# Layer-1 blocks three steps later, and a reworked end of the last piece, in a recommendation-tower kernel

## The chip, the cores and the metric

The program runs on one core of one Trainium2 chip. The metric is device time in microseconds (us): the median of 3 runs. Beside it stands one execution taken by the hardware profiler, from which all rows below come. Its span runs from the first to the last instruction of the program.

## The reference

For 1024 samples, 40 tables give a row of 16 floats each: `e` is 1024 x 40 x 16. Three layers follow, each an outer product of the running x with e, contracted by a kernel of 128 outputs, with a sum over the 16 columns kept for the last MLP:

```python
for k in (k0, k1, k2):
    x = jnp.einsum('bhd,bmd,ohm->bod', x, x0, k)
    outputs.append(jnp.sum(x, axis=-1))
...
h = jnp.concatenate([z, dense_ctx], axis=1)          # 3*128 + 16 columns
h = jnp.maximum(h @ W_top1 + b_top1, 0.0)            # 512
h = jnp.maximum(h @ W_top2 + b_top2, 0.0)            # 256
y = h @ W_top3                                       # 1
```

All in float32. Layer 3 needs only its sum over the columns, so it can be done on sums.

## The kernel before, in words

**Tiling.** The samples are cut into 8 tiles of 128, a tile into 4 groups of 32, a group into 4 chunks of 8. Group S is number `4*T + g`; chunk K is number `4*S + c`. Tile 0 and tile 7 are written out; tiles 1 to 6 are one hardware loop (`all_tiles`, `Fori(1, TILES - 1)`), so each engine jumps back five times, at the starts of groups 8, 12, 16, 20 and 24.

**Order of work.** Every engine walks through the same list of 40 steps a group, ten a chunk (`in_steps`). At a step it does first its `others` (the extra jobs whose number is that step), then its part of the step's bank. Engines are tied by semaphores only, so one may be several steps ahead.

**PE (TensorE).** Each step is one PSUM bank of layer 2 (`bank`, L745 to L752): three matmuls of 128x512 over a ring of five banks `Y`. The banks of even steps are scaled by ACT (ScalarE, `bank_work`, L590, four instructions) and added by POOL (GpSimd, L375 and L379); those of odd steps belong to the chunk before and are taken by DVE (VectorE, `fold`, L465, four instructions). A bank of the ring is written again five steps later. So the bank of step 6 waits for the fold that DVE does at step 1 (`wait_dve_bank(K - 1, 0)`), and the banks of steps 16, 26 and 36 for those of steps 11, 21 and 31.

PE's other jobs in a group: seven blocks of layer 1 for the next group (`add_block`, L659, at the steps of `BLOCK_AT`), each on a product that DVE has made; `make_G` (L671) at steps 6, 16, 26 and 36; `prep` at 20; ten `z3_part` (L683) of layer 3.

**DVE's other jobs.** The products of layer 1 (`product`, L429, 120x512, two inputs in SBUF) stand at the steps of `PRODUCT_AT`: those of blocks 1 and 2 both at step 1, ahead of the fold of step 1; blocks 3 and 4 at 11; 5 and 6 at 21; block 0 a group ahead at 31. `sum_x2` (L449) opens each chunk. `x_low` stands at 36 and `sum_z1` at 38; ACT's `x_high`, which waits for all seven blocks, stands at 34. The very first group uses lists of its own (`BLOCK_LATE`).

**SP's queue.** It issues in order: the stores and loads of the group after next, then `load_shifts` for blocks 0 to 3, each waiting for PE's use of that block (`prod_used`), then `load_blocks`, which waits for ACT's copy at step 22, then the loads for blocks 4 to 6.

**The end.** The MLP is done in five pieces; four of them (28 outputs) run beside tile 7 or just behind it. Of the last piece (`BESIDE + k`, k from 0 to 6, samples 896 to 1023) the parts of W1 that need only layer 1 and the dense columns are done early (`dense_begin`). Then come the last `make_G`, the 40 `z3_part`, a copy of z3 by ACT, and seven outputs in series: four of W1 (`dense_output`, k below 4, L723 with z2 and L724 with z3), two of W2 (L728, which waits for all four activations), one of W3 (L733, which waits for both). All seven activations are ACT's (`activate`, L570 to L574).

Of the kernel before, what the change touches and what calls it, by code (L numbers as in the profile page):

```python
# [12 lines left out]
TILES = B // TILE_B  # L13
# [3 lines left out]
ALL_GROUPS, ALL_CHUNKS = TILES * GROUPS, TILES * TILE_CHUNKS  # L17
# [27 lines left out]
PIECES = ((0, 256), (256, 512), (512, 768), (768, 896), (896, 1024))  # L45
OUTPUTS = 7
# [3 lines left out]
BESIDE = OUTPUTS * (len(PIECES) - 1)  # L50
# [5 lines left out]

AHEAD_AT = 31
PRODUCT_AT = [None, 1, 1, 11, 11, 21, 21]
BLOCK_AT = [2, 5, 8, 15, 18, 25, 28]
X_HIGH, X_LOW, SUM_Z1 = 34, 36, 38  # L60

PRODUCT_LATE = [13, 16, 19, 22, 25, 28, 31]
# [13 lines left out]
COPY_Z2 = 20  # L76
DENSE_FIRST = 4

LATE = 2
DENSE_AT = ([5 * n for n in range(DENSE_FIRST)]  # L80
            + [66 + 4 * n for n in range(BESIDE - LATE - DENSE_FIRST)])


def build(nc, ids, offs, table, ident_in, mask_in, k0a_in, k0b_in, k1_in, k2_in, w1_in, wide_hbm,
          b1_in, w2_in, b2_in, w3_in, out):
    f32, f32r, i32 = mybir.dt.float32, mybir.dt.float32r, mybir.dt.int32
    ALU, ACT, AX = mybir.AluOpType, mybir.ActivationFunctionType, mybir.AxisListType
    ctx = ExitStack()
    with ctx:
        def sb(name, shape, dt=f32, align=32):  # L90
            return ctx.enter_context(nc.sbuf_tensor(name, shape, dt, align_bytes=align))

        def sem(name):
            return ctx.enter_context(nc.semaphore(name))
# [5 lines left out]
        ident = sb("ident", [128, 128])  # L100
# [5 lines left out]
        b1 = sb("b1", [128, 4])  # L106
        b2 = sb("b2", [128, 2])
        w1 = sb("w1", [128, 3, 512])
        w2 = sb("w2", [128, 4, 256])
        w3 = sb("w3", [128, 2])  # L110
# [9 lines left out]
        dense, w1d = wide[:, 0:B], wide[:, B:B + 512]  # L120
# [11 lines left out]
        z1 = sb("z1", [H, B])  # L132
        z2 = sb("z2", [H, B])
        z3 = sb("z3", [H, B])
        h1 = sb("h1", [128, 4, PIECE])
        h2 = sb("h2", [128, 2, PIECE])
# [7 lines left out]
        def bank(name):  # L144
            return ctx.enter_context(nc.psum_tensor(name, [128, 512], f32))

        Y = [bank(f"Y{i}") for i in range(RING)]
        pP, pX1, pG = bank("pP"), bank("pX1"), bank("pG")
# [5 lines left out]
        idx_in, consts_in, w0_in, k1_loaded, tail_in = map(  # L154
            sem, ("idx_in", "consts_in", "w0_in", "k1_loaded", "tail_in"))
# [21 lines left out]
        z1_ready = sem("z1_ready")  # L177
# [8 lines left out]
        z2_ready = sem("z2_ready")  # L186
        z3_ps = sem("z3_ps")
        z3_ready = sem("z3_ready")
        mlp_ps = sem("mlp_ps")
        mlp_act = sem("mlp_act")  # L190
        stored = sem("stored")

        block = ctx.enter_context(nc.Block())

        def tail_bank(n):


            w = PIECES[-1][1] - PIECES[-1][0]
            return (pX1, Y[1], Y[3], Y[0], Y[2], Y[4], pP)[n - BESIDE][:, 0:w]
# [37 lines left out]
        def _(sp):  # L237
# [99 lines left out]
            all_tiles(sp, tile)  # L337

            sp.wait_ge(tail_in, 96)
            sp.wait_ge(mlp_act, OUTPUTS * len(PIECES))  # L340
            sp.dma_start(out.rearrange("b one -> one b"), y).then_inc(stored, 16)
            sp.wait_ge(stored, 16)

# [65 lines left out]
        def _(dve):  # L409
# [35 lines left out]
            def sum_x2(K, t):  # L445
                dve.wait_ge(stt_done, STTS * (K + 1))
                if due(K - 1):
                    dve.wait_ge(g_ps, K - 1)
                dve.tensor_reduce(x2[:, t % 2, :],  # L449
                                  acc[:, t % ACCS, :, :].rearrange("p a h -> p h a"),  # L450
                                  AX.X, ALU.add).then_inc(x2_ready, 1)
# [61 lines left out]
                fold(ALL_CHUNKS - 1, TILE_CHUNKS - 1, d, 2 * d + 1)  # L513
            sum_x2(ALL_CHUNKS - 1, TILE_CHUNKS - 1)

        @block.scalar
        def _(act):
            act.preload_act_table(ACT.Relu)
# [42 lines left out]
            def activate(n):  # L561
                piece, k = divmod(n, OUTPUTS)
                lo, hi = PIECES[piece]
                w = hi - lo
                ps = pP[:, 0:w] if n < BESIDE else tail_bank(n)
                if n == 0:
                    act.wait_ge(tail_in, 96)
                act.wait_ge(mlp_ps, n + 1)
                if k < 4:
                    a = act.activation(h1[:, k, 0:w], ps, ACT.Relu, bias=b1[:, k:k + 1])  # L570
                elif k < 6:
                    a = act.activation(h2[:, k - 4, 0:w], ps, ACT.Relu, bias=b2[:, k - 4:k - 3])
                else:
                    a = act.activation(y[:, lo:hi], ps[0:1, :], ACT.Copy)  # L574
                a.then_inc(mlp_act, 1)
# [53 lines left out]
            activate(BESIDE - 1)  # L629
            copy_z2(TILES - 1)  # L630
            copy_z3(TILES - 1, pG)
            for n in range(BESIDE, OUTPUTS * len(PIECES)):
                activate(n)

        @block.tensor
        def _(pe):
# [25 lines left out]
            def make_G(K, T, t, prepared=None):  # L662
                g, c = divmod(t, CHUNKS)
                pe.wait_ge(x2_ready, K + 1)
                if prepared is not None:
                    pe.wait_ge(eT_ready, prepared)
                if c == 0:
                    pe.wait_ge(eBlk_in[g % 2], 16 * CHUNK_B * fills(T, g))
                if due(K):
                    pe.wait_ge(g_copied, K)  # L670
                pe.matmul(pG[:, 0:GCOLS], x2[:, t % 2, :],  # L671
                          eBlk[:, g % 2, c, :, :].rearrange("n b m -> n (b m)"), start=True,
                          stop=True).then_inc(g_ps, 1)
# [14 lines left out]

            def dense_begin(n):
                k = n - BESIDE  # L690
                if k == 0:
                    pe.wait_ge(z1_ready, ALL_GROUPS)
                else:
                    pe.wait_ge(stt_done, STTS * (ALL_CHUNKS - 1) + BANK_M * k)
                b, o = slice(*PIECES[-1]), slice(k * 128, (k + 1) * 128)
                ps = tail_bank(n)
                pe.matmul(ps, w1[:, 0, o], z1[:, b], start=True, stop=False)
                pe.matmul(ps, w1d[:, o], dense[:, b], start=False, stop=False)

            def dense_output(n):  # L700
                piece, k = divmod(n, OUTPUTS)
                lo, hi = PIECES[piece]
                b, w = slice(lo, hi), hi - lo
                ps = pP[:, 0:w] if n < BESIDE else tail_bank(n)
                if n == 0:
                    pe.wait_ge(tail_in, 96)
                    pe.wait_ge(wide_ready, 2)
                    pe.wait_ge(z3_ready, TILES - 2)
                if n == DENSE_FIRST:
                    pe.wait_ge(z3_ready, TILES - 1)  # L710
                if 0 < n < BESIDE:
                    pe.wait_ge(mlp_act, n)
                if k == 0:
                    tiles = -(-hi // TILE_B)
                    pe.wait_ge(z1_ready, tiles * GROUPS)
                    pe.wait_ge(z2_ready, tiles)
                    pe.wait_ge(z3_ready, tiles)
                if k < 4:
                    o = slice(k * 128, (k + 1) * 128)
                    if n < BESIDE:  # L720
                        pe.matmul(ps, w1[:, 0, o], z1[:, b], start=True, stop=False)  # L721
                        pe.matmul(ps, w1d[:, o], dense[:, b], start=False, stop=False)
                    pe.matmul(ps, w1[:, 1, o], z2[:, b], start=False, stop=False)  # L723
                    a = pe.matmul(ps, w1[:, 2, o], z3[:, b], start=False, stop=True)  # L724
                elif k < 6:
                    pe.wait_ge(mlp_act, OUTPUTS * piece + 4)
                    for i in range(4):
                        a = pe.matmul(ps, w2[:, i, (k - 4) * 128:(k - 3) * 128], h1[:, i, 0:w],  # L728
                                      start=i == 0, stop=i == 3)
                else:  # L730
                    pe.wait_ge(mlp_act, OUTPUTS * piece + 6)
                    for i in range(2):
                        a = pe.matmul(ps[0:1, :], w3[:, i:i + 1], h2[:, i, 0:w],  # L733
                                      start=i == 0, stop=i == 1)
                a.then_inc(mlp_ps, 1)

            def wait_act_bank(K, a):
                if due(ABANKS * K + a + 1):
# [15 lines left out]
            def group(T, g, nxt, zero, last):  # L754
# [38 lines left out]
                if nxt:  # L793
                    others.append((PREP, lambda: prep(T, g + 1)))
                    for j, at in enumerate(BLOCK_LATE if is_late(T, g) else BLOCK_AT):
                        others.append((at, lambda j=j: add_block(T, g + 1, j)))
# [24 lines left out]
            for d in range(DBANKS):  # L821
                i = 2 * d + 1
# [4 lines left out]
                else:  # L827
                    wait_dve_bank(K - 1, d)
                bank(i, (GROUPS - 1) % 2, CHUNKS - 1, ABANKS + d).then_inc(y_dve, 1)
            for n in range(4):  # L830
                dense_begin(BESIDE + n)
            dense_output(BESIDE - 2)
            make_G(K, TILES - 1, TILE_CHUNKS - 1)
            dense_output(BESIDE - 1)
            for m in range(M):
                z3_part(TILES - 1, m, pG)
            for n in range(BESIDE, OUTPUTS * len(PIECES)):
                dense_output(n)


def _constants():
# [57 lines left out]
```

## Time and profile before

| | us |
|---|---|
| median of 3 runs | 1332.68 |
| lowest, highest | 1331.91, 1334.24 |
| the profiled execution's own time | 1336.12 |
| its span | 1334.0 |
| PE busy | 1286.6 (96%) |
| DVE busy | 1036.2 (78%) |
| POOL busy | 995.3 (75%) |
| ACT busy | 813.3 (61%) |
| mean granted clock of TensorE | 0.997 of full |

A row of the timeline reads: start, duration, engine, line, operation, output<-inputs, shapes, count, and in brackets how long the engine had sat idle and what ended that. A float32 `pe.matmul` shows as two records, one in the f32r form (k1, wide) as one. Records overlap, since matmuls are pipelined; the chain of waits shows them start to start. A row that covers several instructions (x4) gives their total.

### The profile page before, as it was taken

The numbers are of one execution on the slowest core, as the hardware profiler recorded it, in microseconds if no ns is written. First come the engines' busy times: TensorE is split into PE (matmuls) and PEld (weight loads), VectorE is DVE, ScalarE is ACT, GpSimd is POOL, SyncE is SP. The second block draws the span as 40 slices with busy tenths as digits, with TensorE's granted clock in tenths as the row PEclk, the third lists the DMA queues.
The fourth block names the chain that finished last, engine by engine and source line by source line (L and its number), as shares of the span: only waits on it lengthen the run. The fifth ranks groups of instructions, "written<-read, shape, count | busy, mean of one in ns | idle before, by whom it ended". The sixth has DMA issues, their size and how long they took to land.

```text
span 1334.0 us, 25971 instructions
## 1 busy us (share of the span) xinstructions
PE 1286.6 (96%) x5536; PEld 974.9 (73%) x5536; DVE 1036.2 (78%) x2983; ACT 813.3 (61%) x2806; POOL 995.3 (75%) x867
## 2 busy tenths in 40 slices
PE   2899999999999999999999999999999999999998
PEld 1577777777677776777777777777767777777787
DVE  3688888877878878888787788888788787666563
ACT  2566666666666665666666666666666666655562
POOL 7889888877787887777787778788777777754441
PEclk9999999999999999999999999999999999999999
DMA  6363222222222222122122222212222221210000
GB/s 192 82 193 105 58 55 60 68 71 59 60 69 49 53 68 70 48 68 67 39 64 69 70 48 69 65 39 65 70 64 54 68 55 46 66 47 23 3 1 1
DMA packets 136351, 84.12 MB, mean 63 GB/s; under 512 B 94175, under 2 KB 104671, under 8 KB 135968
## 3 DMA queue, kind: packets, MB, share of 16 engines
q1 hardware_dynamic: 125984, 80.28, 20.9%
q0 software_dynamic: 10240, 2.64, 2.6%
q14 instruction: 108, 0.88, 0.2%
q8 instruction: 19, 0.31, 0.1%
HBM read 76.31 MB, written 3.94 MB: 60 GB/s over the span
## 4 chain that ended last, share of the span: by engine, by line
PE 86%; DVE 6%; issue 4%; POOL 2%; DMA 1%; ACT 1%; DVEq 0%; SPq 0%; ACTq 0%; POOLq 0%
PE Y L750 20%; PE Y L752 19%; PE Y L751 19%; PE pX L659 13%; PE pG L671 5%; PE pP L683 4%; DVE acc L465 4%; DVE prod L429 2%; POOL acc L379 1%; POOL rows L347 1%; PE pP L728 1%; PE pG L683 1%; ACT scaled L590 1%; PE pP L723 0%; PE pP L721 0%
## 5 line engine op out<-in xcount | busy, mean ns | idle before, releaser
L590 ACT ACTIVATE scaled<-Y,eT 128x128 f32<-128x128 f32 x2560 | 731.3, 372 | 466.7 <-PE Y L752 449.1
L465 DVE SCALAR_TENSOR_TENSOR acc<-Y,eT,acc 128x128 f32<-128x128 f32 x2560 | 702.6, 342 | 236.1 <-PE Y L752 227.7
L750 PE MATMUL Y<-k1H,xH 128*128 128x512 f32 x1280 | 635.2, 496 | 4.7 <-DVE acc L465 2.3
L379 POOL TENSOR_TENSOR acc<-acc,scaled 128x512 f32<-128x512 f32 x384 | 498.6, 1299 | 146.0 <-ACT scaled L590 135.9
L752 PE MATMUL Y<-k1H,xL 128*128 128x512 f32 x1280 | 503.1, 393 | 0.0
L751 PE MATMUL Y<-k1L,xH 128*128 128x512 f32 x1280 | 501.6, 392 | 0.0
L347 POOL DMA_INDIRECT rows<-in_table,idx x300 | 299.4, 998 | 50.1 <-issue 23.0
L750 PEld LDWEIGHTS Y<-k1H,xH 128*128 128x128 f32 x1280 | 241.6, 189 | 96.6 <-issue 47.7
L751 PEld LDWEIGHTS Y<-k1L,xH 128*128 128x128 f32 x1280 | 242.6, 190 | 86.4 <-issue 51.7
L752 PEld LDWEIGHTS Y<-k1H,xL 128*128 128x128 f32 x1280 | 240.3, 188 | 56.1
L375 POOL TENSOR_TENSOR acc<-scaled 128x512 f32<-128x512 f32 x128 | 166.4, 1300 | 106.3 <-ACT scaled L590 105.7
L659 PE MATMUL pX<-prod,w 120*128 120x512 f32 x448 | 230.4, 597 | 10.6 <-DVE prod L429 10.6
L429 DVE TENSOR_TENSOR prod<-prod,eRep 120x512 f32<-120x512 f32 x224 | 170.0, 791 | 8.6 <-DMA prod<-e 8.6
L449 DVE TENSOR_REDUCE x<-acc 128x128 f32<-128x512 f32 x128 | 138.1, 1079 | 14.5 <-issue 9.7
L683 PEld LDWEIGHTS pP<-G,k 128*128 128x128 f32 x560 | 105.4, 188 | 28.9
L659 PEld LDWEIGHTS pX<-prod,w 120*128 120x128 f32 x448 | 83.2, 190 | 34.7 <-DVE prod L429 14.6
L683 PE MATMUL pP<-G,k 128*128 (+1 forms) x560 | 107.0, 272 | 0.0
L671 PE MATMUL pG<-eBlk,x 128*128 128x328 f32 x256 | 92.0, 441 | 1.7 <-DVE x L449 1.6
L546 ACT ACTIVATE G<-pG 128x328 f32 (+1 forms) x128 | 59.1, 462 | 4.7 <-PE pG L671 4.7
L671 PEld LDWEIGHTS pG<-eBlk,x 128*128 128x128 f32 x256 | 48.2, 189 | 13.1 <-DVE x L449 2.3
L811 PE MATMUL pP<-ident 128*128 128x128 f32 x16 | 3.8, 429 | 26.4 <-DMA eRep<-e 26.4
L347 POOL DMA_INDIRECT rows<-in_table,idx_all x20 | 24.4, 1221 | 6.1 <-issue 5.8
(64 smaller groups left out, 278.4 us busy)
## 6 DMA issues: line engine op xcount, KB each, us to landing
prod<-e SPq DMA_DIRECT2D x224, 240.0 KB
eRep<-e SPq DMA_DIRECT2D x32, 240.0 KB
rows<-in_table,idx POOLq DMA_INDIRECT x300
eBlk<-eT SPq DMA_DIRECT2D x256, 10.0 KB
e<-rows SPq DMA_DIRECT2D x192, 20.0 KB
G<-in_k SPq DMA_DIRECT2D x1, 2560.0 KB, 10.8
mixed<-e SPq DMA_DIRECT2D x64, 40.0 KB
k<-in_k SPq DMA_DIRECT2D x1, 2560.0 KB, 9.5
```

The lines of the kernel that those rows point to most:

```text
L347: pool.indirect_dma_start(rows[:, half, q, :], None, table, bass.IndirectOffsetOnAxis(which, 0)).then_inc(gathered[half], 16)
L375: pool.tensor_tensor(total, scaled[:, 0, :], scaled[:, 1, :], ALU.add).then_inc(add_done, 1)
L379: pool.tensor_tensor(total, total, scaled[:, i, :], ALU.add).then_inc(add_done, 1)
L429: dve.tensor_tensor(prod[:, j, :], prod[:, j, :], eRep[:, g % 2, :], ALU.mult).then_inc(prod_ready, 1)
L465: dve.scalar_tensor_tensor(total, Y[s % RING][:, q * H:(q + 1) * H], eT[:, g % 2, c, m:m + 1], total, ALU.mult, ALU.add).then_inc(stt_done, 1)
L590: o = act.activation(scaled[:, a, q * H:(q + 1) * H], Y[s % RING][:, q * H:(q + 1) * H], ACT.Copy, scale=eT[:, g % 2, c, m:m + 1])
L659: pe.matmul(pX1[:, :], w0[:, j, :], prod[:, j, :], start=j == 0, stop=j == BLOCKS - 1).then_inc(prod_used, 1)
L671: pe.matmul(pG[:, 0:GCOLS], x2[:, t % 2, :], eBlk[:, g % 2, c, :, :].rearrange("n b m -> n (b m)"), start=True, stop=True).then_inc(g_ps, 1)
L683: a = pe.matmul(bank[:, 0:TILE_B], k2[:, m, :], G[:, bass.ds(T % 2, 1), m, :].rearrange("h one b -> h (one b)"), start=m == 0, stop=m == M ...
L750: pe.matmul(y_, xH[:, half, x], k1H[:, w], start=True, stop=False)
L751: pe.matmul(y_, xH[:, half, x], k1L[:, w], start=False, stop=False)
L752: return pe.matmul(y_, xL[:, half, x], k1H[:, w], start=False, stop=True)
```

## The change

The blocks of layer 1 move on PE from steps 2, 5, 8, 15, 18, 25, 28 to 2, 8, 11, 18, 21, 28, 31; DVE's products stay where they were.

At the end, `dense_begin(BESIDE)`, which writes `pX1`, moves behind the others; between it and them stand `dense_output(BESIDE - 2)` and six spare products of the identity with itself, written to `pX1` and used by nobody. The last piece's seven outputs become `dense_end`: the z2 part of all four W1 outputs first, then the z3 part of all four, then W2 input by input (each of the four activations is used for both W2 outputs as soon as it is there), then W3 likewise. DVE takes the activations of k = 1, 3 and 5, ACT those of k = 0, 2, 4 and 6.

```diff
-BLOCK_AT = [2, 5, 8, 15, 18, 25, 28]
+BLOCK_AT = [2, 8, 11, 18, 21, 28, 31]
...
-LATE = 2
+LATE, IDLE = 2, 6
...
         @block.vector
...
             sum_x2(ALL_CHUNKS - 1, TILE_CHUNKS - 1)
+            w = PIECES[-1][1] - PIECES[-1][0]
+            dve.wait_ge(tail_in, 96)
+            for k in (1, 3, 5):
+                dve.wait_ge(mlp_ps, BESIDE + k + 1)
+                to, bias = (h1[:, k, 0:w], b1[:, k:k + 1]) if k < 4 else (
+                    h2[:, k - 4, 0:w], b2[:, k - 4:k - 3])
+                dve.tensor_scalar(to, tail_bank(BESIDE + k), bias, 0.0, ALU.add,
+                                  ALU.max).then_inc(mlp_dve, 1)
...
         @block.scalar
...
-            for n in range(BESIDE, OUTPUTS * len(PIECES)):
-                activate(n)
+            for k in range(0, OUTPUTS, 2):
+                activate(BESIDE + k)
...
         @block.tensor
...
+            def dense_end():
+                pe.wait_ge(z2_ready, TILES)
+                for k in range(4):
+                    pe.matmul(tail_bank(BESIDE + k), w1[:, 1, k * 128:(k + 1) * 128], z2[:, b],
+                              start=False, stop=False)
+                pe.wait_ge(z3_ready, TILES)
+                for k in range(4):
+                    pe.matmul(tail_bank(BESIDE + k), w1[:, 2, k * 128:(k + 1) * 128], z3[:, b],
+                              start=False, stop=True).then_inc(mlp_ps, 1)
+                for i in range(4):
+                    if i % 2:
+                        pe.wait_ge(mlp_dve, i // 2 + 1)
+                    else:
+                        pe.wait_ge(mlp_act, BESIDE + i // 2 + 1)
+                    for k in range(2):
+                        a = pe.matmul(tail_bank(BESIDE + 4 + k), w2[:, i, k * 128:(k + 1) * 128],
+                                      h1[:, i, 0:w], start=i == 0, stop=i == 3)
+                        if i == 3:
+                            a.then_inc(mlp_ps, 1)
+                ps = tail_bank(BESIDE + 6)[0:1, :]
+                pe.wait_ge(mlp_act, BESIDE + 3)
+                pe.matmul(ps, w3[:, 0:1], h2[:, 0, 0:w], start=True, stop=False)
+                pe.wait_ge(mlp_dve, 3)
+                pe.matmul(ps, w3[:, 1:2], h2[:, 1, 0:w], start=False, stop=True
+                          ).then_inc(mlp_ps, 1)
...
-            for n in range(4):
-                dense_begin(BESIDE + n)
+            pe.wait_ge(z1_ready, ALL_GROUPS)
+            dense_begin(BESIDE + 1)
+            dense_begin(BESIDE + 2)
             dense_output(BESIDE - 2)
+            dense_begin(BESIDE + 3)
+            for i in range(IDLE):
+                pe.matmul(pX1[:, 0:128], ident[:, :], ident[:, :], start=True, stop=True)
+            dense_begin(BESIDE)
             make_G(K, TILES - 1, TILE_CHUNKS - 1)
             dense_output(BESIDE - 1)
             for m in range(M):
                 z3_part(TILES - 1, m, pG)
-            for n in range(BESIDE, OUTPUTS * len(PIECES)):
-                dense_output(n)
+            dense_end()
```

SP's last store waits for `mlp_act` at `BESIDE + 4` instead of 35, as ACT makes four of the last seven outputs.

## Rows read from the trace of the kernel before

**Rows 1.** PE's waits between 60 and 1300 us: total, times, longest.
```profile
PE pX L659 <- DVE prod L429: 8.4, 7, 2.4
PE Y L750 <- DVE acc L465: 2.3, 6, 0.8
```

**Rows 2.** Timeline of DVE and PE behind the jump to group 16.
```profile
657.17 1.05 DVE L449 TENSOR_REDUCE x<-acc 128x128 f32<-128x512 f32 x1 [1.86 <-issue]
658.14 2.35 DVE L429 TENSOR_TENSOR prod<-prod,eRep 120x512 f32<-120x512 f32 x2
660.42 4.21 DVE L465 SCALAR_TENSOR_TENSOR acc<-Y,eT,acc 128x128 f32<-128x128 f32 x16
...
658.88 1.13 PE L659 MATMUL pX<-prod,w 120*128 120x512 f32 x2 [0.99 <-DVE prod L429]
661.59 0.50 PE L750 MATMUL Y<-k1H,xH 128*128 128x512 f32 x1 [0.33 <-DVE acc L465]
```

**Rows 3.** Chain of waits: start, start-to-start time, of a bank's matmul, block, make_G.
```profile
1247.30 0.86 PE pX L659 x2
1248.16 0.23 PE Y L750
...
1248.86 0.55 PE pG L671 x2
```

**Rows 4.** Timeline at step 37 of group 15, ahead of that jump.
```profile
651.83 0.40 PE L752 MATMUL Y<-k1H,xL 128*128 128x512 f32 x1
652.50 1.18 DVE L465 SCALAR_TENSOR_TENSOR acc<-Y,eT,acc 128x128 f32<-128x128 f32 x4
```

**Rows 5.** Timeline at steps 1 and 6 of group 17 (no jump).
```profile
697.09 3.01 DVE L465 SCALAR_TENSOR_TENSOR acc<-Y,eT,acc 128x128 f32<-128x128 f32 x11
699.25 0.65 PE L750 MATMUL Y<-k1H,xH 128*128 128x512 f32 x1
```

**Rows 6.** Timeline behind the jumps to groups 12, 16 (POOL) and 24.
```profile
499.06 1.05 DVE L449 TENSOR_REDUCE x<-acc 128x128 f32<-128x512 f32 x1 [1.96 <-issue]
500.03 3.64 DVE L429 TENSOR_TENSOR prod<-prod,eRep 120x512 f32<-120x512 f32 x2
500.17 1.27 POOL L375 TENSOR_TENSOR acc<-scaled 128x512 f32<-128x512 f32 x1
502.05 1.50 PE L659 MATMUL pX<-prod,w 120*128 120x512 f32 x2 [2.38 <-DVE prod L429]
505.25 1.04 PE L750 MATMUL Y<-k1H,xH 128*128 128x512 f32 x1
...
658.39 1.55 POOL L375 TENSOR_TENSOR acc<-scaled 128x512 f32<-128x512 f32 x1
...
968.95 1.05 DVE L449 TENSOR_REDUCE x<-acc 128x128 f32<-128x512 f32 x1 [2.00 <-issue]
971.92 1.13 PE L659 MATMUL pX<-prod,w 120*128 120x512 f32 x2 [2.39 <-DVE prod L429]
974.63 0.50 PE L750 MATMUL Y<-k1H,xH 128*128 128x512 f32 x1 [0.33 <-DVE acc L465]
```

**Rows 7.** Windows with the clock below full (column before the DMA share).
```profile
502.70:506.10 3.40, 3.40 (x8) 2.14 (x7) 3.40 (x11) 0.00 (x0) 1.02 (x2) 0.50 0.35 36
1315.00:1318.40 3.40, 3.40 (x19) 3.40 (x18) 0.00 (x0) 0.31 (x1) 0.00 (x0) 0.51 0.00 0
```

**Rows 8.** Timeline of the end.
```profile
1313.33 0.82 PE L671 MATMUL pG<-eBlk,x 128*128 128x328 f32 x2 [1.62 <-DVE x L449]
1314.68 10.83 PE L683 MATMUL pG<-G,k 128*128 128x128 f32 x80
1325.55 0.28 ACT L558 ACTIVATE z<-pG 128x128 f32<-128x128 f32 x1 [10.23 <-PE pG L683]
1330.96 0.60 PE L733 MATMUL pP<-h,w 128*1 128x128 f32 x4 [0.46 <-ACT h L572]
```

More of the change, by code:

```diff
@@ L190, in build @@
         mlp_act = sem("mlp_act")
+        mlp_dve = sem("mlp_dve")
         stored = sem("stored")
@@ L339, in _ @@
             sp.wait_ge(tail_in, 96)
-            sp.wait_ge(mlp_act, OUTPUTS * len(PIECES))
+            sp.wait_ge(mlp_act, BESIDE + 4)
             sp.dma_start(out.rearrange("b one -> one b"), y).then_inc(stored, 16)
@@ L690, in dense_begin @@
                 k = n - BESIDE
-                if k == 0:
-                    pe.wait_ge(z1_ready, ALL_GROUPS)
-                else:
+                if k:
                     pe.wait_ge(stt_done, STTS * (ALL_CHUNKS - 1) + BANK_M * k)
@@ L703, in dense_output @@
                 b, w = slice(lo, hi), hi - lo
-                ps = pP[:, 0:w] if n < BESIDE else tail_bank(n)
+                ps = pP[:, 0:w]
                 if n == 0:
@@ L710, in dense_output @@
                     pe.wait_ge(z3_ready, TILES - 1)
-                if 0 < n < BESIDE:
+                if n > 0:
                     pe.wait_ge(mlp_act, n)
@@ L719, in dense_output @@
                     o = slice(k * 128, (k + 1) * 128)
-                    if n < BESIDE:
-                        pe.matmul(ps, w1[:, 0, o], z1[:, b], start=True, stop=False)
-                        pe.matmul(ps, w1d[:, o], dense[:, b], start=False, stop=False)
+                    pe.matmul(ps, w1[:, 0, o], z1[:, b], start=True, stop=False)
+                    pe.matmul(ps, w1d[:, o], dense[:, b], start=False, stop=False)
                     pe.matmul(ps, w1[:, 1, o], z2[:, b], start=False, stop=False)
@@ L725, in dense_output @@
                 elif k < 6:
-                    pe.wait_ge(mlp_act, OUTPUTS * piece + 4)
                     for i in range(4):
@@ L730, in dense_output @@
                 else:
-                    pe.wait_ge(mlp_act, OUTPUTS * piece + 6)
                     for i in range(2):
@@ L735, in dense_output @@
                 a.then_inc(mlp_ps, 1)
+            def dense_end():
+                b = slice(*PIECES[-1])
+                w = PIECES[-1][1] - PIECES[-1][0]
+                pe.wait_ge(z2_ready, TILES)
[22 more added lines that the diff above has]
+                          ).then_inc(mlp_ps, 1)
             def wait_act_bank(K, a):
```

## The prediction

> **What bounds the kernel now.** I read the page first (shares of busy time), then PE's waits, then the timeline around each of those waits, then the chain of waits, and last the windows for the clock. PE is busy for 96% of the span, and between 60 and 1300 us all that it waits for are 8.4 us for products ahead of the blocks of layer 1 and 2.3 us for folds ahead of banks [rows 1]. So the kernel is bound by PE's own work; a moved job is worth only what it does to those 10.7 us, to TensorE's clock, and to the end, where PE has nothing beside the last piece.
>
> The waits are not spread: the long ones lie behind the five jumps of the loop (groups 8, 12, 16, 20, 24). The rows show why. DVE's first instruction behind the jump starts 1.86 us after its last one ("issue": it waited for nothing that the profile shows). Then come sum_x2, the products of blocks 1 and 2 and the fold of step 1. PE, who is ahead, stands at step 5 for 0.99 us (block 1 wants its product), does the block and the bank of step 5, and stands again for 0.33 us at the bank of step 6, which wants that fold: it ends at 660.42 + 4.21/4 = 661.47, and the bank starts at 661.59 [rows 2]. Two different waits, and the second ends last.
>
> Behind the jumps to groups 12 and 24 it is worse: PE idles 2.38 and 2.39 us. There the two products took 3.64 us instead of 2.35; in group 12 POOL's add starts 0.14 us behind DVE's product and both run at once, in group 16 the add starts 0.25 us behind (658.39 against 658.14) and the first product goes through undisturbed [rows 2, 6]. After the idle of 2.38 us TensorE's clock is granted at 0.50 (1.2 of its 2.4 GHz) over 502.7 to 506.1; after that of 2.39 us the matmul lengths stay the usual ones (1.13 for the block against 1.50) [rows 6, 7].
>
> **The blocks three steps later, ordinary groups: nothing.** A block costs 0.86 us on PE, start to start [rows 3]. Seven are removed and seven added per group. With the new list PE is one block early at steps 5 to 10, 15 to 20 and 25 to 30, level at the others. PE's bank of step 6 then comes 0.86 us earlier against DVE's fold of step 1. In group 17 that fold ends at 697.09 + 3 x 0.27 + 0.28 = 698.2 and the bank starts at 699.25: 1.05 of slack, 0.2 after the shift [rows 5]; the least of all groups of the loop without a jump. At steps 16 and 26 the folds themselves come earlier, as DVE has caught up with PE at steps 9 and 19 and gets those banks one block earlier. So no wait appears; bounds 0 and +0.1 us per group. DVE's products all precede the new steps by more than before. ACT's copy at step 34 waits for block 6, now at step 31: three steps of about 0.69 (three matmuls of 0.23 [rows 3]) are left, cost nothing. SP's loads wait for the blocks: that of block 3 now for step 18, still ahead of the wait for step 22 that stands behind it in the queue; that of block 6 for step 31, and behind it stand the next group's stores, which wait for gathers that end later; each load is wanted some 30 steps on. POOL's queue waits for stores of a group earlier. I take nothing for all of these; if a transfer did come late, it would show as a product waiting for a DMA, and PE would lose what is beyond 0.2.
>
> **The same, behind the jumps: the wait changes its name.** Block 1 is no longer at step 5, so the 0.99 us go. But the bank of step 6 still wants the fold, and DVE's order is the same. PE's bank starts when the fold lets it, with one block fewer done: +0.86, which has to be done at step 8. What could pay it back: DVE reaches the jump earlier. Its last wait for PE is the bank of step 29, now delivered one block earlier; but from step 31 on the banks come as before, and at step 37 DVE is only 652.50 - (651.83 + 0.40) = 0.27 us behind the bank [rows 4], of which I take 0.13 as the bare hand-over between the two engines (0.12 from the fold's end at 661.47 to PE's start at 661.59 [rows 2]). So DVE gains 0.14 and not 0.86. Per jump: +0.86 - 0.14 = +0.72.
>
> These 0.14 us do something else. The first product starts 0.14 us earlier, 0.24 to 0.42 ahead of POOL's add at all five jumps, the distance at which it was not slowed. From DVE's last instruction ahead of the jump (start of sum_x2 minus its idle) to the bank of step 6: 661.59 - 655.31 = 6.28 in group 16, 505.25 - 497.10 = 8.15 in group 12 (plus 0.4 lost in the rest of the slow stretch, half of 505.25 to 506.1), 974.63 - 966.95 = 7.68 in group 24 [rows 2, 6, 7]. All become 6.14. So group 12 gains 8.55 - 6.14 - 0.86 = 1.55, group 24 gains 0.68, and the three others (groups 8 and 20 look like 16) lose 3 x 0.72 = 2.16. Sum -0.1, bounds +3.6 (nothing won by the two) and -2.2 (nothing lost by the three).
>
> The Trainium skill, "SBUF — State Buffer", section "SBUF: two separate sides", has it that of a DVE operation with two SBUF inputs and a GpSimd operation the one that "starts first gets the pair for the whole instruction" and the other waits. By that rule group 12's product, first by 0.14 us in the rows, would not have been slowed; the two products took 3.64 us, so the order of the recorded starts did not decide. By the rule alone the 0.14 us would win nothing, and this term would be +3.6 in place of -0.1; I go by the rows.
>
> **The clock.** The new idle is one piece: PE ends bank 4 at 657.89 (658.88 - 0.99), does the bank of step 5 (0.69) and make_G (0.55) [rows 3] until 659.13, and waits until 661.45: 2.3 us, at five places. Idles so long in this trace: 2.38 (clock fell) and 2.39 (it did not); at the end 1.62, and it fell too [rows 6 to 8]. Such a stretch costs 3.4 us at half the clock, 1.7 us of work [rows 7], and here PE's work is what everybody waits for, so nothing covers it (in group 12 of before half of it lay beside the fold that was late anyway). Bounds 0 and 5 x 1.7 = 8.5; I take half of the places, 2.5 x 1.7 = +4.2.
>
> **The end.** (a) After 1.62 us of idle ahead of the last make_G the clock is at 0.51 over 1315.0 to 1318.4, inside the chain of 80 z3 matmuls [rows 7, 8]: 3.4 x 0.49 = 1.7 us. The same matmuls stand there as before in another order, and twelve records more, the six spare products, at (10.83 - 1.7) / 80 = 0.114 each 1.4 us. PE's other work ends at 1313.33 - 1.62 = 1311.7, one dense_begin (0.35) of it now last; so the spare products run from 1311.35 to 1312.7 and that dense_begin until 1313.1, and the idle ahead of 1313.33 is 0.2 us. DVE's folds set 1313.33, so the spare products hide; at half clock they would take 2.8 and cost about 1. I take -1.7; bounds -1.9 and +1.0. (b) From the end of the chain, T = 1325.51, to W3's start, 1330.96, is 5.45 us [rows 8]. New: eight z2 records run into the copy of z3, T + 0.75; the z3 parts end at T + 1.14, 1.36, 1.59, 1.81 (0.23 a pair, 0.27 for the last record's own length); ACT (0.37, the length of its other activations) has the first at T + 1.55, DVE and ACT the others by 1.75, 2.0 and 2.2, while PE takes W2's 16 records from T + 1.6 on without a gap, 16 x 0.114 and the tail: T + 3.3 and 3.6; the two halves of h2 at T + 3.75 and 3.95; W3's second half starts at T + 4.0 and its two records end at T + 4.4 against 1330.96 + 0.60 = T + 6.05. Gain 1.6; with the hand-overs that I can't see, -1.5. For DVE's operation on 128x128 from PSUM, which before has not in this form, the nearest rows are its fold instructions (4.21 / 16 = 0.26) and above it sum_x2 (1.05) [rows 2]: bounds 0.26 and 1.05, I take 0.35. At 1.05 the gain is 0.5. Nothing is queued behind DVE's new waits; SP waits for the same last activation.
>
> **Sum.** -0.1 + 4.2 - 1.7 - 1.5 = +0.9 us. The profiled execution took 1336.12, 3.4 above the median of 1332.68; I carry the difference over and not the level: 1333.6 us. About 0.2% (2.7 us) is what a measurement can tell from no change.
>
> **Rivals.** *The clock falls at four or five jumps* (slower): one mechanism, the single idle of 2.3 us at the bank of step 6, which decides once the clock follows it at more than three of the five places; for it speaks that the 1.62 at the end was enough, against it the 2.39 that was not. -3.3 + 6.8 or 8.5 = +3.5 to +5.2: 1336.2 to 1337.9. Chance 0.22. *The clock holds, or falls once* (faster): -3.3 to -1.6, 1329.4 to 1331.1; 0.22, of which half without any fall. *DVE is early by the whole 0.86*, if the hand-over at step 37 doesn't hold it back: another 0.72 x 5 = 3.6, idles of 1.6 and hardly a fall, 1326; the 0.27 in [rows 4] speaks against it; 0.06. *The slack of 0.2 us at step 6 isn't there* and the ordinary groups wait too: 20 x 0.2 = +4 on top, 1337.6; 0.05. My forecast, two or three falls: 0.45.
>
> **Chances and range.** Faster by over 0.2%: the case without a fall (0.12), the early DVE (0.06) and a little of the forecast's lower edge: 0.2. Slower by over 0.2%: 0.22 + 0.05 and a little of its upper edge: 0.3. Within: 0.5. The range reaches from the case without a fall to that with four: 1329.3 to 1337.5.
>
> **What would show it.** In PE's waits the name L659 <- DVE prod L429 goes from the loop, and Y L750 <- DVE acc L465 grows from 2.3 to some 12 us, five of them 2.2 to 2.5 us long, behind the jumps; DVE's "issue" stays near 1.9. If those are below 1.5 us, my 0.14 is wrong; if product and add no longer overlap at all, the faster rival holds. The clock falls two or three times in the loop and not in the last chain, whose 80 records take 9.1 us instead of 10.83. From the end of that chain to the end of W3: 4.4 to 4.6 us instead of 6.05. A wait L429 <- DMA would show the loads late.

## The result: 14 us slower

| | before | after |
|---|---|---|
| median, us | 1332.13 | 1345.99 |
| lowest to highest | 1330.18 to 1334.24 | 1339.82 to 1348.31 |
| span of the profiled execution | 1334.0 | 1345.4 |

Both medians are over six runs. The medians differ by 13.9 us; the ratio is 1.0094 (12.5 us), 95% interval 1.0067 to 1.0120. The forecast was 1333.6 with a range up to 1337.5, so the time lies outside it on the slow side. The runs of after fall in two heaps, 1340 (two runs) and 1345 to 1348 (four). The mean granted clock, recorded for every run, goes the same way: 0.995 and 0.996 of full in the two, 0.991 or 0.992 in the four. The profile of after is of one of the four.

PE's waits of after between 60 and 1300 us (total, times, longest), against [rows 1]:

```profile
PE Y L786 <- DVE acc L466: 18.7, 9, 3.7
```

The wait for products is gone; all that is left is the wait for folds, at the bank of step 6. Before, the waits for products and for folds together were 10.7 us. The five long ones stand behind the five jumps, and the four short ones (1.40, 0.67, 0.39, 0.38) in the written-out first tile and at the entry of the loop. The timeline of after behind the jumps to groups 12 and 16, first DVE and POOL, then PE, against [rows 2, 6]:

```profile
503.21 1.07 DVE L450 TENSOR_REDUCE x<-acc 128x128 f32<-128x512 f32 x1 [1.85 <-issue]
504.20 2.35 DVE L430 TENSOR_TENSOR prod<-prod,eRep 120x512 f32<-120x512 f32 x2
504.42 1.58 POOL L376 TENSOR_TENSOR acc<-scaled 128x512 f32<-128x512 f32 x1
507.64 0.50 PE L786 MATMUL Y<-k1H,xH 128*128 128x512 f32 x1 [2.48 <-DVE acc L466]
...
660.14 1.09 DVE L450 TENSOR_REDUCE x<-acc 128x128 f32<-128x512 f32 x1 [2.16 <-issue]
661.05 1.29 POOL L376 TENSOR_TENSOR acc<-scaled 128x512 f32<-128x512 f32 x1
661.14 3.41 DVE L430 TENSOR_TENSOR prod<-prod,eRep 120x512 f32<-120x512 f32 x2
665.65 0.50 PE L786 MATMUL Y<-k1H,xH 128*128 128x512 f32 x1 [3.54 <-DVE acc L466]
```

Both kinds of jump of before are back: in group 12 the two products take 2.35 us and PE idles 2.48, in group 16 they take 3.41 and PE idles 3.54. And now the clock falls behind most of them. The windows of after with the half clock, against [rows 7]; a row has start and end, length, then the busy us of PE, PE's weight loads, DVE, ACT and POOL with their counts, and last the granted clock, the DMA share and the GB/s:

```profile
349.60:353.00 3.40, 3.40 (x9) 2.31 (x9) 2.45 (x11) 1.48 (x5) 0.67 (x2) 0.50 0.26 31
667.10:670.40 3.30, 3.30 (x7) 1.88 (x7) 1.60 (x7) 1.02 (x4) 2.25 (x2) 0.50 0.27 74
824.10:830.80 6.70, 5.53 (x11) 3.72 (x12) 4.31 (x17) 1.48 (x5) 2.39 (x3) 0.50 0.32 67
984.50:991.20 6.70, 5.31 (x11) 3.54 (x12) 4.53 (x17) 1.48 (x5) 2.53 (x3) 0.50 0.30 64
```

The two long stretches begin inside the idle, 1.2 to 1.4 us before PE's bank starts (825.27 and 985.89); 5.5 and 5.3 us of each lie beside PE's work.

The following table is read from the two timelines. "Last fold to bank 6" is the time from the end of DVE's last fold ahead of the jump to PE's bank of step 6; "length" goes from one group's first bank to the next one's.

| group | DVE's issue idle, before / after | first product | last fold to bank 6 | length |
|---|---|---|---|---|
| 8 | 1.94 / 1.89 | 0.68 / 0.68 | 6.35 / 6.33 | 39.38 / 41.77 |
| 12 | 1.96 / 1.85 | 1.97 / 0.68 | 8.15 / 6.28 | 41.71 / 40.15 |
| 16 | 1.86 / 2.16 | 0.68 / 1.75 | 6.27 / 7.66 | 39.30 / 43.13 |
| 20 | 1.90 / 2.02 | 0.68 / 1.90 | 6.31 / 7.68 | 39.31 / 44.14 |
| 24 | 2.00 / 2.11 | 1.94 / 1.81 | 7.67 / 7.67 | 40.69 / 44.03 |

The five lengths sum to 200.4 before and 213.2 after: +12.8 us. The groups of the loop that follow no jump have 38.96, 39.03 and 38.49 us, against 38.96, 39.06 and 38.49. Groups 0 to 3 are 1.4 us longer in sum: 0.85 in groups 1 to 3, and 0.6 in group 0, which belongs to this execution and not to the change, since the first group has lists of its own and its wait of 1.40 us is 0.76 in e1 with the same steps (0.77 in before). PE's first bank starts 0.5 us later (39.24 against 38.78 us). At the end 3.2 us are won, against [rows 8]:

```profile
1329.27 9.20 PE L694 MATMUL pG<-G,k 128*128 128x128 f32 x80
1339.92 0.72 DVE L524 TENSOR_SCALAR h<-Y,b 128x128 f32<-128x128 f32 x2 [12.06 <-PE Y L754]
1340.09 2.00 PE L762 MATMUL Y<-h,w 128*128 128x128 f32 x16
1342.55 0.38 PE L770 MATMUL pP<-h,w 128*1 128x128 f32 x2
```

From the start of the z3 chain to the end of W3 it is 1342.93 - 1329.27 = 13.66 us instead of 1331.56 - 1314.68 = 16.88. The chain is 1.63 us shorter, the rest 1.59. In sum 12.8 + 1.4 + 0.5 - 3.2 = 11.5 us; the two spans differ by 11.4.

### The profile page after: what moved, and what is told of

It is laid out like the page before. It is cut to its first block, busy times and chain, and to the rows that moved or that the text cites. A ratio compares the mean times of both kernels' runs of the same rounds, so it can differ in the third digit from the quotient of the medians.

```text
span 1345.4 us, 25985 instructions
## 1 busy us (share of the span) xinstructions
PE 1291.9 (96%) x5548; PEld 978.9 (73%) x5548; DVE 1045.9 (78%) x2986; ACT 812.6 (60%) x2803; POOL 996.0 (74%) x867
## 4 chain that ended last, share of the span: by engine, by line
PE 90%; DVE 5%; issue 2%; DMA 1%; POOL 1%; ACT 0%; DVEq 0%; SPq 0%; POOLq 0%
PE Y L786 21%; PE Y L788 21%; PE Y L787 20%; PE pX L670 14%; PE pG L682 5%; PE pP L694 5%; DVE acc L466 3%; DVE prod L430 2%; PE pP L736 1%; PE pG L694 1%; POOL rows L348 1%; PE pP L732 0%; PE pP L730 0%; PE pP L733 0%; PE pG L658 0%
## 5 line engine op out<-in xcount | busy, mean ns | idle before, releaser
L786 PE MATMUL Y<-k1H,xH 128*128 128x512 f32 x1280 | 637.2, 498 | 21.1 <-DVE acc L466 18.7
L430 DVE TENSOR_TENSOR prod<-prod,eRep 120x512 f32<-120x512 f32 x224 | 175.4, 815 | 8.6 <-DMA prod<-e 8.6
## 6 DMA issues: line engine op xcount, KB each, us to landing
G<-in_k SPq DMA_DIRECT2D x1, 2560.0 KB, 12.5
```

The costliest lines, as they stand in the source:

```text
L430: dve.tensor_tensor(prod[:, j, :], prod[:, j, :], eRep[:, g % 2, :], ALU.mult).then_inc(prod_ready, 1)
L786: pe.matmul(y_, xH[:, half, x], k1H[:, w], start=True, stop=False)
```

## The experiments

The kernel before was timed again beside each set: 1335.15 in the first (e1 to e4), 1334.55 in the second (e5 to e8), 1334.16 in the third (e9 to e12). Ratios are against that.

**e1, the blocks alone.** The kernel before with one line changed.

```diff
-BLOCK_AT = [2, 5, 8, 15, 18, 25, 28]
+BLOCK_AT = [2, 8, 11, 18, 21, 28, 31]
```

> The kernel before with nothing changed but BLOCK_AT. Theory (the loss is all at the five loop jumps, where PE now meets one idle of 2.5 to 3.7 us at the bank of step 6 and the clock falls behind it; the new end gains 3 us): slower than before by 13.9 + 3 = 15 to 18 us, 1346 to 1350; five waits Y <- DVE acc of over 2 us in the profile. Rival (the new end costs, or both share the loss): the blocks alone are at most 8 us slower.

Measured: 1346.63 us, ratio 1.0100 (1.0068 to 1.0131), 13 us slower by ratio (9 to 17); expected were 15 to 18, and the time is in the expected 1346 to 1350. The whole loss is the blocks': the rival (at most 8 us) is out. Its profiled execution was one of the quick ones (span 1338.9): all five first products took 0.68 or 0.69 us, PE waited 2.44 to 2.49 us five times, and the clock fell after three of them. Its five groups behind the jumps sum to 205.3 us. With the old steps they sum to 200.4 in before, 196.4 in e2 and 202.6 in e6. So even with every product quick the new steps lose.

**e2, the end alone.** The kernel after with the old steps.

```diff
-BLOCK_AT = [2, 8, 11, 18, 21, 28, 31]
+BLOCK_AT = [2, 5, 8, 15, 18, 25, 28]
```

> The kernel after with BLOCK_AT put back to the old steps; the new end stays. Theory: the end gains 1.3 us by order and up to 1.7 us by the clock: 1328.5 to 1331, and the waits in the loop are those of before (1.0 to 2.4 us at the blocks, 0.33 at the banks). Rival (the end is part of the loss): 1332 or above.

Measured: 1332.67 us, ratio 0.9981 (0.9966 to 0.9995), 2.5 us faster. The time itself is above the expected 1328.5 to 1331 and in the rival's "1332 or above", but the kernel before took 3 us more in this set than in the first comparison, so the ratio is what can be compared. By it the end is a gain, of 0.7 to 4.5 us.

**e3, DVE's fold first.** The kernel after with products 1 and 2 behind the folds of steps 1 and 3.

```diff
-PRODUCT_AT = [None, 1, 1, 11, 11, 21, 21]
+PRODUCT_AT = [None, 2, 4, 11, 11, 21, 21]
```

> The kernel after with DVE's products of blocks 1 and 2 at steps 2 and 4, behind the folds of steps 1 and 3, instead of both at step 1 ahead of the fold. Theory (PE waits for the fold, and the products only stand ahead of it in DVE's order): the wait at the bank of step 6 shrinks from 2.5 to 3.7 us to about 0.5, what is left shows as waits of 0.2 to 1 us at the bank of step 8 or the block of step 8, the clock hardly falls: 1328 to 1334. Rival (the jump makes DVE late by some 2 us and whatever the order PE waits that long): waits of over 2 us stay at the jumps, only with other names, and the time stays above 1340.

Measured: 1325.60 us, ratio 0.9939 (0.9921 to 0.9956), some 21 us faster than the kernel after by the two ratios, and 2.4 us below the expected 1328 to 1334. DVE and PE of this kernel behind the jump to group 16:

```profile
655.52 1.07 DVE L450 TENSOR_REDUCE x<-acc 128x128 f32<-128x512 f32 x1 [1.86 <-issue]
656.50 1.12 DVE L466 SCALAR_TENSOR_TENSOR acc<-Y,eT,acc 128x128 f32<-128x128 f32 x4
657.54 1.02 DVE L430 TENSOR_TENSOR prod<-prod,eRep 120x512 f32<-120x512 f32 x1
658.49 1.11 DVE L466 SCALAR_TENSOR_TENSOR acc<-Y,eT,acc 128x128 f32<-128x128 f32 x4
...
657.68 0.50 PE L786 MATMUL Y<-k1H,xH 128*128 128x512 f32 x1 [0.20 <-DVE acc L466]
```

The issue idle is the same, but the fold ends at 657.6 and PE waits 0.20 us instead of 3.54. From the last fold to bank 6 it is 4.0 to 4.2 us at all five jumps. The product that now starts 0.8 us behind POOL's add takes 1.0 us and not 1.75. The clock stays full in the loop. So with the two products out of the fold's way a late DVE costs PE only 0.2 us at a jump.

**e4, no jumps.** The kernel after with tiles 1 to 6 written out.

```diff
-            with eng.Fori(1, TILES - 1) as t:
+            for t in range(1, TILES - 1):
```

> The kernel after with tiles 1 to 6 written out (a Python loop in place of the hardware loop), same instructions and same order otherwise. Theory (DVE's 2 us without an instruction behind each jump are the source; without them the new steps cost nothing): no issue idle of 2 us on DVE, no PE wait of over 1 us in the tiles 1 to 7, clock full: 1319 to 1325. Rival (the products slowed beside POOL's adds are enough by themselves, or fetching the longer code costs): waits of over 1 us at tile starts stay, above 1330.

Measured: 1323.92 us, as expected, ratio 0.9924 (0.9908 to 0.9941). Behind what was the jump to group 16, DVE and PE:

```profile
653.19 1.07 DVE L450 TENSOR_REDUCE x<-acc 128x128 f32<-128x512 f32 x1
654.16 2.33 DVE L430 TENSOR_TENSOR prod<-prod,eRep 120x512 f32<-120x512 f32 x2
...
657.58 0.50 PE L786 MATMUL Y<-k1H,xH 128*128 128x512 f32 x1 [0.34 <-DVE acc L466]
```

No idle ahead of sum_x2, the products still 2.33 us long (1.72 and 0.68), and PE's wait is 0.34. So it takes both, a DVE that is 2 us late and the two products ahead of the fold; taking either away is enough. The edit takes the jumps from all engines, not from DVE alone; that DVE's is the one that counts rests on PE's waits, all of which name DVE's fold.

**e5, POOL's adds short.** They add 16 of 512 columns, so the output lacks the rest.

```diff
-pool.tensor_tensor(total, scaled[:, 0, :], scaled[:, 1, :], ALU.add)
+pool.tensor_tensor(total[:, 0:16], scaled[:, 0, 0:16], scaled[:, 1, 0:16], ALU.add)
```

(and the later adds alike; `acc` is cleared once at the start)

> The kernel after, but POOL adds only 16 of the 512 columns of each bank (the output lacks the rest). With the adds gone from beside DVE's products, theory (the products of blocks 1 and 2 are slowed only by POOL's adds: 0.68 us each instead of 1.75 and, at some jumps, 1.8 to 1.9 for the first): at every jump DVE's last fold to PE's bank of step 6 takes 6.3 - 1.07 = 5.2 us, never 7.7; PE's wait there is 1.3 to 1.5 us and the clock stays full in the loop; 1331 to 1336. Rival (the long first product comes from something else in DVE, such as the jump itself): some jumps still show 7.6 and a first product of 1.8 us.

Measured: 1322.68 us, 8 us below the lowest expected. Most of that is in tile 0, whose groups became shorter as well (36.11 instead of 36.5 to 37.0, and 32.8 instead of 37.2 for the first: 6.4 us in sum). At the jumps it is as expected: first and second product 0.68 to 0.71 us at all five, though in group 16 the issue idle was 2.05 and POOL's add came 0.17 us ahead of the product; 5.2 to 5.4 us from the last fold to bank 6; five waits of 1.41 to 1.44 us; the clock full. DVE and POOL behind the jump to group 16:

```profile
651.08 1.28 DVE L431 TENSOR_TENSOR prod<-prod,eRep 120x512 f32<-120x512 f32 x2
650.91 0.22 POOL L376 TENSOR_TENSOR acc<-scaled 128x16 f32<-128x16 f32 x1 [2.16 <-ACT scaled L602]
```

The long products are the doing of POOL's adds. Idles of 1.4 us never brought the clock down here.

**e6, the end without spare products** (old steps).

```diff
-LATE, IDLE = 2, 6
+LATE, IDLE = 2, 0
```

> The old steps and the new end, but without the six spare products. Theory (they hold the clock up): against the kernel before the order of the end alone wins 1.3 to 1.6 us; the clock may be at half inside the chain of 80 z3 matmuls, which then takes 10.8 us instead of 9.2, so 0 to 1.7 us slower than the new end with spares. Rival (they do nothing, the idle is too short or the records of other work hold the clock): chain of 9.2 us in the profile and the same time as with them within 0.5 us.

Measured: 1333.33 us, ratio 0.9986 (0.9970 to 1.0002), against 0.9981 (0.9966 to 0.9995) with spares: not told apart. Its make_G came after an idle of 1.84 us, and the clock did not fall all the same:

```profile
1315.45 0.82 PE L682 MATMUL pG<-eBlk,x 128*128 128x328 f32 x2 [1.84 <-DVE x L450]
...
1316.80:1326.00 9.20, 9.19 (x82) 9.20 (x83) 0.00 (x0) 0.57 (x2) 0.00 (x0) 1.00 0.00 0
```

In e1's profile, without spares too, it did not fall either. So of three profiles without them (before, e1, e6) it fell in one, for 1.6 us. What the spares are worth on average stays open; by these profiles it lies between 0 and 1.6 us.

Its loop shows how much is chance. With the same old steps as e2, whose five first products were all quick, three of its five were long, behind an issue idle of 2.07, 1.93 and 1.91 us; PE waited 2.37 or 2.38 us behind each, and the clock fell after two. The last of them:

```profile
970.16 1.05 DVE L450 TENSOR_REDUCE x<-acc 128x128 f32<-128x512 f32 x1 [1.91 <-issue]
971.13 3.69 DVE L430 TENSOR_TENSOR prod<-prod,eRep 120x512 f32<-120x512 f32 x2
971.32 1.27 POOL L376 TENSOR_TENSOR acc<-scaled 128x512 f32<-128x512 f32 x1
```

**e7, fold first but the old steps for PE's blocks.**

```diff
-BLOCK_AT = [2, 8, 11, 18, 21, 28, 31]
-PRODUCT_AT = [None, 1, 1, 11, 11, 21, 21]
+BLOCK_AT = [2, 5, 8, 15, 18, 25, 28]
+PRODUCT_AT = [None, 2, 4, 11, 11, 21, 21]
```

> As the fast kernel with DVE's products of blocks 1 and 2 at steps 2 and 4, but PE's blocks at the old steps (block 1 at 5, block 2 at 8); the new end. Theory (the later steps are what gives room to put the fold first; at the old ones PE now waits for product 1 in every group): waits of 0.2 to 0.6 us at block 1 in the ordinary groups and of 1 to 3 us at the jumps, 1335 to 1350. Rival (only DVE's order matters, the blocks' steps do not): 1324 to 1328, as with the later steps.

Measured: 1367.66 us, ratio 1.0240 (1.0206 to 1.0274), 18 us above the upper end expected. PE's waits between 60 and 1300 us, the longest of them (group 2) with the clock behind it, and that of group 21, an ordinary one:

```profile
PE pX L670 <- DVE prod L430: 30.7, 27, 3.7
...
125.17 1.25 PE L670 MATMUL pX<-prod,w 120*128 120x512 f32 x2 [3.66 <-DVE prod L430]
126.10:129.50 3.40, 3.40 (x9) 2.39 (x8) 1.82 (x6) 0.00 (x0) 0.74 (x2) 0.51 0.29 32
129.50:131.00 1.50, 1.50 (x8) 1.08 (x6) 0.41 (x2) 1.05 (x5) 0.00 (x0) 1.00 0.06 17
...
885.69 1.12 PE L670 MATMUL pX<-prod,w 120*128 120x512 f32 x2 [0.37 <-DVE prod L430]
```

Every ordinary group waits 0.37 to 0.42 us at block 1 and is 0.6 to 0.7 us longer; the groups behind the jumps wait 2.4 us each, with the clock falling after every one. Groups 1 to 4 wait 2.7 to 3.7 us, and those were missed in the expectation. So the rival is out, and the later steps have a use: they are what lets DVE put the fold first. The change moved PE's half of the pair and left DVE's half where it was.

**e8, product 1 made a group ahead** (old steps, new end).

```diff
-AHEAD_AT = 31
+AHEAD_AT, AHEAD2_AT = 31, 33
...
-                    for j in range(0 if late else 1, BLOCKS):
+                    for j in range(0 if late else 2, BLOCKS):
...
                     others.append((AHEAD_AT, lambda: product(T, g + 2, 0)))
+                    others.append((AHEAD2_AT, lambda: product(T, g + 2, 1)))
```

> The old steps and the new end; DVE makes the product of block 1 a group ahead as well (step 33, behind that of block 0 at 31). Theory (what counts is DVE's work between the jump and the fold of step 1, and PE's work at hand meanwhile): no wait at block 1, a wait of 0.5 to 1.2 us at the bank of step 6 behind the jumps, clock full; 1325 to 1330. Rival (the work moved ahead of the jump makes DVE late by as much, or PE waits at steps 36 and 38 in every group): 1330 or more.

Measured: 1341.84 us, ratio 1.0054 (1.0037 to 1.0071): the rival (1330 or more). Behind the jumps it did what it should (38.9 us from group 12 on, no wait above 0.8 us), but the ordinary groups take 39.3, 39.3 and 39.5 us instead of 38.96, 39.06 and 38.49. DVE now ends its last fold ahead of the jump 2.51 us behind the group's first bank instead of 1.87: it has no 0.68 us to spare between steps 31 and 39. Which of its jobs PE then waits for isn't shown, as PE's records name only 0.17 us of the loss.

**e9, spare matmuls in the loop.** The kernel after with PE kept at work ahead of the wait.

```diff
+if s == 6 and g == 0 and not zero and not last:
+    for _ in range(5):
+        pe.matmul(pP[:, 256:512], ident[0:PR, :], w0[:, 0:2, :].rearrange('p j h -> p (j h)'), start=True, stop=True)
```

> The kernel after with five spare float32 matmuls (256 columns, about 2.2 us) ahead of the bank of step 6 in the first group of each turn of the loop, written to columns that nobody reads. Theory (the clock falls because of the idle there, and that is 1.5 to 3 us per jump on top of the wait itself): clock full in the loop, group behind a jump 40.1 us with a short first product and 41.5 with a long one, never 43 to 44; turn 1 has no such idle and loses 1.8 us; 1338 to 1343. Rival (the clock is not what makes 44 us of 41.5, or falls all the same): groups of 43 to 44 us stay, 1346 to 1350.

Measured: 1340.00 us, ratio 1.0035 (1.0022 to 1.0049), as expected (1338 to 1343), 8 us below the kernel after by the two ratios (1.0035 against 1.0094) although turn 1 pays 1.5 us for nothing (39.54 instead of 38.05). PE in group 16, and the clock behind it:

```profile
666.55 2.33 PE L800 MATMUL pP<-w,ident 120*128 120x256 f32 x10
670.46 0.50 PE L786 MATMUL Y<-k1H,xH 128*128 128x512 f32 x1 [1.59 <-DVE acc L466]
...
670.50:674.00 3.50, 3.50 (x14) 2.54 (x15) 3.00 (x12) 1.76 (x7) 1.24 (x1) 1.00 0.19 34
```

The groups behind the jumps are 41.51, 41.51, 41.51 (first product 1.83 to 1.94 us), 40.27 and 40.10 (0.68 us); the same kinds of jump in the kernel after were 43.13, 44.14, 44.03 and 41.77. The wait for the fold ends at the same distance, 7.67 and 6.25 to 6.41 us. The difference, 1.6 to 2.6 us a jump, is the clock's alone.

**e10, both cures.** e3 with tiles 1 to 6 written out.

> Products of blocks 1 and 2 behind the folds (steps 2 and 4), PE's blocks at the later steps, new end, and tiles 1 to 6 written out. Theory (both cures take away the same wait, so they don't add up; what is left of waits in the looped one is 0.2 us at five jumps): 1322 to 1325, within 0.2% of each of the two alone. Rival (they add up, as each takes a wait of its own): 1316 or less.

Measured: 1324.30 us, ratio 0.9923 (0.9907 to 0.9939), as e4 (0.9924) and by 2 us below e3 (0.9939), intervals overlapping. They don't add up, as expected: one wait, two ways to it.

**e11, written out, with the old steps** (new end).

> As the kernel with tiles 1 to 6 written out, but with PE's blocks at the old steps. Theory (the later steps cost only behind a jump; without jumps they are worth nothing either way): within 1.5 us of the written-out kernel with the later steps, 1322 to 1326. Rival (the later steps have a price or a gain of their own in every group): over 3 us apart.

Measured: 1320.71 us, ratio 0.9897 (0.9877 to 0.9918), 3.2 us below e4 by the medians and 3.6 by the ratios, whose intervals just overlap: the rival (over 3 us apart) holds. In the profiles the two differ by 3.0 us: the five groups that followed a jump have 37.67 us against 37.99, 1.6 in sum (PE waits 0.34 us for the fold with the later steps, and not at all with the old ones), groups 1 to 3 have 0.85 us less. The last 0.56 us lie ahead of the first group, where the steps play no part, so the steps' own price is 2.4 us. The later steps have a small price of their own wherever DVE's slack at step 6 is under one block. This is the fastest version, 13.7 us below before by the ratio, and beats both kernels.

**e12, every pair of products behind its folds.**

```diff
-PRODUCT_AT = [None, 1, 1, 11, 11, 21, 21]
+PRODUCT_AT = [None, 2, 4, 12, 14, 22, 24]
```

> The kernel after with every pair of products behind the folds: steps 2, 4, 12, 14, 22, 24. Theory (only the fold behind the jump was short of time; at steps 16 and 26 there is 0.4 to 1.7 us of slack already): the same as with only the first pair moved, 1323 to 1327; PE may wait for block 3 at step 18 or 5 at 28 if these products are now late, by under 0.3 us. Rival (more slack at 16 and 26 lets PE run on): under 1321.

Measured: 1325.61 us, ratio 0.9936 (0.9915 to 0.9957), the same as e3 and as expected. Only the fold behind the jump was short of time.

## Why the prediction was wrong, point by point

The mechanism was the right one: one wait for the fold behind each jump, and the clock falling after it. Two terms were too small. The term for the jumps, -0.1, rested on a first product that would be quick at all five; the lengths without the clock's part give +5.7. The term for the clock, +4.2, came out at +8.3. A third stood at nothing: the waits in tile 0, +0.85.

- **What bounds, and where the wait sits: right.** PE, and the bank of step 6 behind the five jumps. The wait changed its name as said. Forecast were 2.2 to 2.5 us each and some 12 in sum; two were 2.5, three 3.5 to 3.7, and the sum is 18.7.
- **Ordinary groups, nothing: right** inside the loop (38.96, 39.03, 38.49). **Missed: tile 0.** "The least of all groups of the loop" left the written-out tile aside, where slack at step 6 was smaller. Groups 1 to 3 take 110.2 us in after, e1 and e4 and 109.3 to 109.4 in before, e2, e6 and e11: +0.85.
- **+0.86 - 0.14 per jump: the 0.86 right, the 0.14 wrong.** Groups behind a jump with quick products and no fall of the clock take 40.15 us against 39.30: +0.85. DVE did not reach the jump earlier: in both kernels its last fold ends 1.87 us behind the group's first bank. In the group ahead of the jump the fold of step 37 did start 0.14 us closer to its bank (0.13 us), but its four instructions then took 1.33 us instead of 1.18. The step took a start for an end.
- **"The first product is quick at all five jumps": wrong**, and it rested on those 0.14 us. Whether it is quick goes with DVE's issue idle. The six profiles that keep the jumps, both products ahead of the fold and POOL's full adds (before, after, e1, e2, e6, e9) have 30 jumps. With an idle below 1.90 us all 14 first products took 0.68 or 0.69 us; with 2.00 to 2.16 all six took 1.75 to 1.94; with 1.90 to 1.99 five of ten were long. Three of five were long in after; each costs 1.38 us. The term was -0.1; with the two of before and the three of after it is +4.3 + 3 x 1.38 - 2 x 1.38 = +5.7. Its upper bound, +3.6, assumed that no more than two would be long. But the number of long ones is not the change's doing: it was 2, 0 and 3 with the old steps (before, e2, e6) and 3, 0 and 3 with the new ones (after, e1, e9). So of the +5.7 the change owns 4.3, and 1.4 is the luck of these two executions. Why the idle differs from jump to jump is open: e1 with the same steps had 1.81 to 1.99.
- **The clock: mechanism right, size wrong.** I took 2.5 stretches at 1.7 us = +4.2. Measured from the lengths against e9's, with the clock full: 41.77 - 40.2 = 1.6 (group 8), 43.13 - 41.51 = 1.6 (group 16), 44.14 - 41.51 = 2.6 and 44.03 - 41.51 = 2.5: 8.3 us. Four of five idles brought it down, and behind those of 3.70 and 3.61 us the half clock lasted at least 6.7 us. The loop of before had no idle above 2.4 us, so that price stood in none of its rows. The length of the idle alone does not set it: after the 3.66 us in e7 the half clock lasted some 3.4 us. "Half of the places" was a little low as well: of the 17 idles of 2.4 to 2.5 us in before, after, e1, e6 and e7 the clock fell after 12. The bound of 8.5 held, but for another reason than the one given for it. The one fall in the loop of before (41.71 against 40.69, 1.0 us) goes off again: 5.7 + 8.3 - 1.0 = 13.0, against the 12.8 of the five lengths.
- **The end: right in sum, -3.2, and (b) right in sum** (4.46 us from the end of the chain to the end of W3, 4.4 to 4.6 forecast). (a) is right for this pair of profiles only, which is luck: e1 (1.63) and e6 (1.84) show that an idle of 1.6 to 1.8 us brings the clock down only sometimes, so on average it is worth less.
- **The rivals.** The slower one named the right place (four or five falls) but stopped at +5.2, since it kept the quick products. What was missed is that the two join: a long product lengthens the idle from 2.5 to some 3.6 us, and all three idles of that length in after brought the clock down, two of them for the longer stretch. The two bounds, +3.6 and +8.5, were not added into the range; -3.2 + 3.6 + 8.5 = +8.9, 1341.6, would still have been short.

The rule of the Trainium skill quoted in the prediction ("SBUF — State Buffer", section "SBUF: two separate sides", whoever "starts first gets the pair for the whole instruction") speaks of a pair of SBUF ports that DVE and GpSimd share. e5 agrees that the two contend: with POOL's adds short no product is long. On who starts first the recorded starts agree in some places only: in group 16 of after the add is 0.09 us ahead and the first product takes 1.75 us, as the rule has it; in group 12 of before the product is 0.14 us ahead and takes 1.97, in group 12 of e1 it is 0.06 us ahead and takes 0.69. I set the rule aside and should rather have taken from it that a product and an add that start so close together can go either way at every jump.

## What to carry to other kernels

Moving a job away from where its engine waits helps only if nothing else that the engine needs next is behind the same lateness: follow the late engine's own queue (here two products and then the fold) and reorder that. Where an idle can bring TensorE's clock down, work put into it can pay though nobody uses it: in e9 spare matmuls cut idles of 3.5 to 3.7 us down to 1.5 or 1.6, and the clock stayed full. When a time depends on two instructions meeting by 0.1 us, price both outcomes at every place and join them with what follows.

## What the runs showed of the hardware

- DVE starts its first instruction 1.81 to 2.16 us late behind each backward jump of the hardware loop (1.51 to 1.77 in e8, where it comes to the jump 0.64 us later); ACT shows such idles too, 1.58 to 1.88 in before, and PE none. Written out, e4 has none of it and is some 23 us faster than after (ratio to the kernel before 0.9924 against 1.0094).
- A product of 120x512 with both inputs in SBUF takes 0.68 us alone. Beside a GpSimd add of 128x512 the slowed ones at the jumps took 1.74 to 2.02, and the add, 1.28 us alone, took 1.5 to 1.75 where it was the slowed one.
- The half clock came after 12 of 17 idles of 2.4 to 2.5 us, after two of three of 2.7 (e7) and after all of 3.5 to 3.7 (3.54, 3.61, 3.70 in after, 3.66 in e7). It lasted some 3.4 us after those of 2.4 to 2.7, of 3.54 and of 3.66, and at least 6.7 us after 3.61 and 3.70. It did not come after 1.4 us (five times in e5) nor after 1.49 to 1.59 (three times in e9), and came after 1.6 to 1.8 us once in three times.
